# One of four history-weight blocks of tiles 3 to 7: exponential into SBUF, product on GpSimd

## What was changed

History blocks h = 13, 17, 21, 25 and 29 (the second block of tiles 3 to 7), whose slots are s = 7, 11, 15, 19 and 23, are handled another way. ScalarE reads their arguments from PSUM and writes the exponential into the place in `e_hist`; GpSimd multiplies there, in place, at the end of its gains of the slot; VectorE skips them. The waits count accordingly: TensorE may write the next block's arguments when ScalarE has read these, and the contraction waits for GpSimd too.

```diff
--- before.py
+++ after.py
@@ -142,6 +142,8 @@
     CATCH_UP, BLANK_SLOT, PAD_SLOT = NG4 + 1, 18, GROUPS - 6
     UNITS_AT = {s: (s + 5,) for s in range(CATCH_UP)} | {CATCH_UP: (CATCH_UP + 5, CATCH_UP + 6)} | {
         s: (s + 6,) for s in range(CATCH_UP + 1, UNITS_H - 6)}
+    POOLED_AT = {s: s + 6 for s in range(NG4 + 3, UNITS_H - 6, NG4)}
+    POOLED = tuple(POOLED_AT.values())
     LEAD_TURN, LEAD_DT, LEAD_OWN = 7, 9, 4
 
 
@@ -305,6 +307,7 @@
         u_done, uhi_done, ulo_done, wx_used = (
             sem(n) for n in ("u_done", "uhi_done", "ulo_done", "wx_used"))
         dth_done = sem("dth_done")
+        pool_weighted = sem("pool_weighted")
         first_soft, first_step, less_made = sem("first_soft"), sem("first_step"), sem("less_made")
         gate_done, g_raw, g_done = sem("gate_done"), sem("g_raw"), sem("g_done")
         feat_done, sq_done, ms_done, rms_done = (sem(n) for n in ("feat_done", "sq_done", "ms_done", "rms_done"))
@@ -343,6 +346,18 @@
             sem(n) for n in ("gu_done", "sg_done", "hf_done", "hhi_done", "hlo_done"))
         dp_done, out_block, res_done, out_done = (sem(n) for n in ("dp_done", "out_block", "res_done", "out_done"))
 
+
+        def by_vector(h):
+
+            return h - sum(1 for pooled in POOLED if pooled < h)
+
+        def weights_of(h):
+
+            d, j = divmod(h, 2 * HB)
+            tb, half = divmod(j, 2)
+            by_block = dtu_t[:, d % RT, tb, 2 * BLK * half:2 * BLK * (half + 1)].rearrange(
+                "p (r x) -> p r x", r=2).unsqueeze(2).broadcast_to([P, 2, NS, BLK])
+            return e_hist[h // 2 % RE][:, 2 * half:2 * half + 2], by_block
 
         def args_of(h):
 
@@ -693,8 +708,10 @@
                     elif h == 2:
                         pe.wait_ge(b_placed, BT)
                         pe.wait_ge(g_raw, 3)
+                    elif h - 1 in POOLED:
+                        pe.wait_ge(exp_done, h)
                     else:
-                        pe.wait_ge(weighted_done, {3: 2, 4: 3, 5: 4}.get(h, h))
+                        pe.wait_ge(weighted_done, {3: 2, 4: 3, 5: 4}.get(h, by_vector(h)))
                     for i in range(2):
                         r = slice(BLK * (2 * half + i), BLK * (2 * half + i + 1))
                         last = pe.matmul(args_of(h)[:, 512 * i:512 * (i + 1)], tail_dt[r, d % 2, P * tb:P * (tb + 1)],
@@ -703,7 +720,9 @@
 
                 def contract(d, tb):
 
-                    pe.wait_ge(weighted_done, 2 * HB * d + 2 * (tb + 1))
+                    pe.wait_ge(weighted_done, by_vector(2 * HB * d + 2 * (tb + 1)))
+                    if 2 * HB * d + 1 in POOLED:
+                        pe.wait_ge(pool_weighted, POOLED.index(2 * HB * d + 1) + 1)
                     if tb == 1 or d >= 1:
                         pe.wait_ge(tdtu_done, min(d + 2, DT))
                     elif d == 0:
@@ -741,7 +760,7 @@
                     pe.wait_ge(yg_done, d + 1)
                     if d == 0:
                         pe.wait_ge(wo_in, 16)
-                        pe.wait_ge(weighted_done, UNITS_H)
+                        pe.wait_ge(weighted_done, by_vector(UNITS_H))
                     for t in range(TM):
                         last = pe.matmul(op[t][:, :], yg[:, d, P * t:P * (t + 1)], wo[:, d, :], start=(d == 0),
                                          stop=(d == DT - 1))
@@ -1000,14 +1019,21 @@
                 def copy_turned(d):
                     act.wait_ge(tdtu_made, d + 1)
                     if d >= RT:
-                        act.wait_ge(weighted_done, 2 * HB * (d - RT + 1))
+                        act.wait_ge(weighted_done, by_vector(2 * HB * (d - RT + 1)))
+                        if 2 * HB * (d - RT) + 1 in POOLED:
+                            act.wait_ge(pool_weighted, POOLED.index(2 * HB * (d - RT) + 1) + 1)
                     act.activation(dtu_t[:, d % RT].rearrange("p b c -> p (b c)"), tp_dtu[d],
                                    ACT.Copy).then_inc(tdtu_done, 1)
 
                 def exponentials(h):
 
                     act.wait_ge(args_done, h + 1)
-                    act.activation(args_of(h), args_of(h), ACT.Exp).then_inc(exp_done, 1)
+                    made = args_of(h)
+                    if h in POOLED:
+                        act.wait_ge(contracted, (h // 2 - RE) // HB + 1)
+                        made = weights_of(h)[0]
+                    source = args_of(h).rearrange("p (r n x) -> p r n x", r=2, n=NS) if h in POOLED else args_of(h)
+                    act.activation(made, source, ACT.Exp).then_inc(exp_done, 1)
 
                 def decays(s):
 
@@ -1264,16 +1290,12 @@
 
                 def weighted(h):
 
-                    d, j = divmod(h, 2 * HB)
-                    tb, half = divmod(j, 2)
                     dve.wait_ge(exp_done, h + 1)
-                    dve.wait_ge(tdtu_done, d + 1)
+                    dve.wait_ge(tdtu_done, h // (2 * HB) + 1)
                     if h // 2 >= RE:
                         dve.wait_ge(contracted, (h // 2 - RE) // HB + 1)
-                    by_block = dtu_t[:, d % RT, tb, 2 * BLK * half:2 * BLK * (half + 1)].rearrange(
-                        "p (r x) -> p r x", r=2).unsqueeze(2).broadcast_to([P, 2, NS, BLK])
-                    dve.tensor_tensor(e_hist[h // 2 % RE][:, 2 * half:2 * half + 2],
-                                      args_of(h).rearrange("p (r n x) -> p r n x", r=2, n=NS), by_block,
+                    product, by_block = weights_of(h)
+                    dve.tensor_tensor(product, args_of(h).rearrange("p (r n x) -> p r n x", r=2, n=NS), by_block,
                                       ALU.mult).then_inc(weighted_done, 1)
 
                 def gate_y(d):
@@ -1356,7 +1378,8 @@
                             tail_sums(d)
                     mine = UNITS_AT.get(s, ())
                     for h in mine[:1]:
-                        weighted(h)
+                        if h not in POOLED:
+                            weighted(h)
                     if s == 2:
                         tail_sums(2)
                     read_group(s)
@@ -1489,6 +1512,13 @@
                     pool.tensor_tensor(gain[:, s % RG], dtu_o[:, d % 2:d % 2 + 1, :].broadcast_to([P, 4, OWN]),
                                        bb[:, 4 * g4:4 * g4 + 4, :], ALU.mult).then_inc(drive_done, 1)
 
+                def weighted_by_pool(h):
+
+                    pool.wait_ge(exp_done, h + 1)
+                    pool.wait_ge(tdtu_done, h // (2 * HB) + 1)
+                    product, by_block = weights_of(h)
+                    pool.tensor_tensor(product, product, by_block, ALU.mult).then_inc(pool_weighted, 1)
+
                 def enter(s):
 
                     d, g4 = divmod(s, NG4)
@@ -1508,6 +1538,8 @@
                         drive(s + 2)
                     if s + 1 < GROUPS and late_carry:
                         enter(s + 1)
+                    if s in POOLED_AT:
+                        weighted_by_pool(POOLED_AT[s])
                     if s == 0:
                         softplus_begin(pool, 2)
                     if s == 1:
```

## The computation

```python
dt = softplus(ts @ W_dt.T + b_dt)                     # (b, L, 1024)
A = -exp(A_log)                                        # (1024, 16)
state = state * exp(dt_t[..., None] * A) + (dt_t * u_t)[..., None] * B_t[:, None, :]
y_t = einsum('bdn,bn->bd', state, C_t)
```

## Where the time went without the edit

| what | before |
|---|---|
| median of 3 runs | 322.44 us (321.06 to 324.08) |
| profiled execution, its own time | 321.66 us |
| its span on the slowest core (core 1) | 319.5 us (the cores: 313.0 to 319.5) |
| busy: PE / DVE / ACT / POOL | 279.7 / 259.3 / 197.6 / 204.2 us |
| granted TensorE clock, mean of core 1 | 0.94 |
| history products on DVE (L1275) | 38.8 us, 32 of 1214 ns |
| history exponentials on ACT (L1010) | 32.3 us, 32 of 1010 ns |

### Profiler output for the unedited kernel

The page is one execution under the profiler, slowest core; times in us unless marked ns, Lnnn a source line. Parts: engine busy times, 40 slices in busy tenths (PEclk is TensorE's granted clock), DMA queues, the critical chain, the costliest instruction groups (busy, mean ns, idle before and its releaser), DMA issues.

```text
span 319.5 us, 4895 instructions; the slowest of 8 cores (313.0 to 319.5 us)
## 1 busy us (share of the span) xinstructions
PE 279.7 (88%) x1639; PEld 191.7 (60%) x1639; DVE 259.3 (81%) x320; ACT 197.6 (62%) x409; POOL 204.2 (64%) x196
## 2 busy tenths in 40 slices
PE   6799988889795998998989789689996789999994
PEld 2377745434461755665656456366654679888993
DVE  3599997977988689999998999994959697797732
ACT  3486667776995668597699984646705344444421
POOL 2286761487769719959499698645103577977850
PEclk9999999987997799997997989979997699999999
DMA  6934403699000000000000000000057216345101
GB/s 101 272 96 129 147 25 91 145 286 362 4 0 0 2 1 1 2 0 2 0 2 2 0 2 0 0 2 0 27 139 204 81 52 185 96 127 159 52 0 66
DMA packets 12320, 22.87 MB, mean 72 GB/s; under 512 B 2413, under 2 KB 3925, under 8 KB 12168
## 3 DMA queue, kind: packets, MB, share of 16 engines
q1 hardware_dynamic: 12296, 22.57, 25.4%
HBM read 21.60 MB, written 0.96 MB: 71 GB/s over the span
## 4 chain that ended last, share of the span: by engine, by line
PE 34%; DVE 23%; ACT 15%; issue 11%; POOL 9%; DMA 5%; SPq 3%; DVEq 0%; POOLq 0%; ACTq 0%
PE bank L736 8%; ACT bank L1023 5%; POOL gain L1489 4%; PE bank L700 4%; PE bank L51 4%; PE bank L714 4%; PE bank L52 4%; PE bank L53 4%; DVE bank L1288 3%; DVE xc L1199 3%; DMA x_raw<-x 2%; DVE e_hist L1275 2%; DVE q L1389 2%; DVE prod L1298 2%; ACT bank L1010 1%
## 5 line engine op out<-in xcount | busy, mean ns | idle before, releaser
L1288 DVE TENSOR_TENSOR_SCAN bank<-bank,gain 128x1024 f32<-128x1024 f32 x32 | 73.3, 2292 | 9.8 <-ACT bank L1023 6.3
L1489 POOL TENSOR_TENSOR gain<-dtu_o,bb 128x1024 f32<-128x1024 f32 x32 | 75.2, 2357 | 6.7 <-DVE bank L1288 6.5
L736 PE MATMUL bank<-prod,ident 128*128 128x256 f32 x256 | 69.0, 417 | 2.0 <-DVE prod L1298 2.0
L736 PEld LDWEIGHTS bank<-prod,ident 128*128 128x128 f32 x256 | 50.9, 205 | 25.5 <-DVE prod L1298 10.0
L1023 ACT ACTIVATE bank<-dt,a_neg 128x255 f32<-128x255 f32 x128 | 53.0, 463 | 0.0
L1275 DVE TENSOR_TENSOR e_hist<-bank,dtu_t 128x1024 f32<-128x1024 f32 x32 | 38.8, 1214 | 11.7 <-ACT bank L1010 11.3
L700 PE MATMUL bank<-a_diag,tail_dt 32*128 32x512 f32 x128 | 36.4, 660 | 10.4 <-DVE e_hist L1275 10.2
L1010 ACT ACTIVATE bank<-bank 128x1024 f32<-128x1024 f32 x32 | 32.3, 1010 | 18.3 <-PE bank L700 18.3
L1298 DVE TENSOR_TENSOR prod<-bank,cc 128x1024 f32<-128x1024 f32 x32 | 38.9, 1214 | 0.6
L1537 POOL TENSOR_TENSOR wg_lo<-q,wg_hi 128x512 fp32r<-128x512 f32 (+1 forms) x14 | 17.0, 1225 | 23.6 <-ACT wg_hi L1120 23.5
L51 PE MATMUL bank<-xt_hi,wg_hi 128*128 128x256 f32 (+1 forms) x88 | 25.5, 290 | 1.5 <-DVE xt_lo L1409 1.5
(11 more groups left out here) (201 smaller groups left out, 601.3 us busy)
## 6 DMA issues: line engine op xcount, KB each, us to landing
wraw<-w_in SPq DMA_DIRECT2D x16, 256.0 KB, 4.5
q<-qw_gu SPq DMA_DIRECT2D x12, 256.0 KB, 3.7
bb<-bc_scratch SPq DMA_DIRECT2D x4, 512.0 KB, 8.4
cc<-bc_scratch SPq DMA_DIRECT2D x4, 512.0 KB, 13.0
wo<-w_out SPq DMA_DIRECT2D x1, 2048.0 KB, 18.9
q_late<-qw_gu SPq DMA_DIRECT2D x8, 256.0 KB, 3.8
q_late<-qw_d SPq DMA_DIRECT2D x6, 256.0 KB, 4.2
x_raw<-x SPq DMA_DIRECT2D x4, 256.0 KB, 7.2
```

Source lines behind the costliest of these rows:

```text
L736: last = pe.matmul(yp, ident[:, :], prod[:, s % RP, n, :], start=False, stop=(g4 == NG4 - 1 and n == 3))
L1288: dve.tensor_tensor_scan(state[s % 2], state[s % 2], gain[:, s % RG].rearrange("p n t -> p (n t)"), 0.0, ALU.mult, ALU.add).then_inc(h_don ...
L1489: pool.tensor_tensor(gain[:, s % RG], dtu_o[:, d % 2:d % 2 + 1, :].broadcast_to([P, 4, OWN]), bb[:, 4 * g4:4 * g4 + 4, :], ALU.mult).then_ ...
```

## Forecast, written ahead of the run

No single engine was taken to set the pace; a tile of four slots takes 20.7 us. Terms summed to about 0 per tile, with 0.1 us gain allowed, 0.5 us in all: 321.9 us, range 318.0 to 326.5 us.

## Timing with the edit

New time over old: 0.9941, so faster.

| what | before | after |
|---|---|---|
| median of 20 runs each | 322.98 us | 321.22 us |
| ratio, 95% interval | | 0.9941 (0.9918 to 0.9965) |
| profiled execution, its own time | 321.66 us | 321.74 us |
| its longest span | 319.5 us (core 1) | 320.0 us (core 0) |
| busy DVE / POOL | 259.3 / 204.2 us | 254.8 / 215.9 us |

The kernel is 0.6% faster, 1.9 us at the ratio, after VectorE lost 5 products of 1.2 us and GpSimd gained 5 of 2.35 us. Ratios, and means over executions, leave out those in the chip's slower state (four of the twenty after, at 332 to 345 us). The two profiled executions are as long as each other, so the gain isn't to be read from their spans. It has to be looked for slot by slot.

What follows compares the result with a forecast made beforehand.

Steps and rivals of the forecast that it cites:

- VectorE's freed 1.2 us a tile turns into idle time ahead of the tile's first scan: At the first scan of a tile, which waits for carry and decays: 1.23 us, 6.2 us in all, become VectorE idle time.
- GpSimd's product fits its hole: Between carry's entry and softplus add on GpSimd: a 2.36 us product fits, with 0.2 to 0.4 us to spare.
- ScalarE's write to SBUF costs next to nothing: ScalarE's exponential written to SBUF: may cost 0.05 us, in a stretch where ScalarE waits for the carry.
- The rest of the loop ... is unchanged: Rest of each tile: two slots of VectorE, arguments, sums, contraction and carry stay as they were; sum about 0 per tile.
- 0.1 us of gain per tile: Allowance in each tile for reads that come earlier, 0.5 us in all.

## Afterwards

### Why the prediction was nearly right

The forecast was 321.9 us with 318.0 to 326.5 us: a gain of about half a microsecond at most. Measured were 321.22 us beside 322.98 us, and the ratio 0.9941 is a gain of 1.9 us. The result within 1% was given the highest chance, and came. The nearly right total is in part luck: most of the gain was not in the forecast, and the time it started from was the median of three runs, 0.5 us under that of twenty.

The main cause of the outcome, that five products of 1.2 us less on VectorE moved the time by only 0.6%, is that VectorE was not what the tiles waited for. A tile is 128 channels: four slots, each with one scan of VectorE. The main cause of the small gain, as far as it can be shown, is where TensorE's clock is low at the end of the stage.

- **That VectorE's freed 1.2 us a tile turns into idle time ahead of the tile's first scan** was right for the tiles' length. The scan waits for ScalarE's decays, and they for the carry. Its idle time went from 0.51 to 1.80 us, and tiles take 20.7 or 19.6 us before and after. With GpSimd's five products left out too, the kernel measured 0.9943 of before, the same as with them (0.9941). That such a scan never waits for VectorE was read from one tile and is not so everywhere: ahead of the scan of group 12 VectorE had not idled on any core. There the scan came 0.27 us earlier with the change, and the next slot took 0.26 us longer, so nothing was left of it.
- **That GpSimd's product fits its hole** was right in three tiles, with 0.6 us left where I had reckoned 0.2 to 0.4 us, and close in the fourth, with 0.3 us left on seven cores and an overrun of 0.54 us on one. That cost about 0.13 us. The product took 2.35 us, not more than GpSimd's gains, which are of the same size (2.36 us). Made twice, it overran the hole by 1.87 us in a tile, and the kernel took 335.16 us in one run.
- **That ScalarE's write to SBUF costs next to nothing** was right: 1.02 us for 1.01 us.
- **"The rest of the loop ... is unchanged", with 0.1 us of gain per tile** was the step that failed. At the end of the stage it changed. TensorE may start the arguments of the next history block as soon as ScalarE has read the bank, and VectorE's read of the group comes 1.2 us earlier. So TensorE ends its work of slot 23 earlier by 0.48 us, counted from the scan of group 24, and idles 2.48 us instead of 2.00 us ahead of its next arguments, those of block 31. The granted clock then falls to 0.50 there, where VectorE sets the pace, and is back at 1.00 when the contraction of the last tile (tile 7) comes. Before, it fell on the contraction and the sums ahead of it. The low stretch is twice as long after the change, 6.7 instead of 3.4 us, and still costs less, for VectorE's slots 24 to 26 take the same 4.79, 4.45 and 3.53 us beside it. The contraction takes 1.95 instead of 2.56 us, and the first scan of tile 7 comes 1.0 us earlier, counted from the scan before it: the slot ahead of it (the one of group 27) takes 6.15 to 6.89 us instead of 7.77 us. That is the largest part of the gain that the two traces show. With TensorE's arguments held back to their old time and all else changed, the slot took 7.77 us again on seven of eight cores, and the kernel measured 0.9964 of before (0.9928 to 1.0001). With the early arguments alone, the read not earlier, the slot took 7.77 to 7.84 us on all cores, and the ratio was 1.0014 (0.9980 to 1.0048). Both halves are needed to bring the fall of the clock forward to slot 24.
- **Not foreseen at all** was some 0.4 us outside the spans: time less longest span is 2.2 us in the kernel before and in the one with the early arguments alone, where GpSimd does what it did, and 1.8 us in every kernel with an instruction more on GpSimd. What it is, no run shows.

What stays open: 1.0 and 0.4 us make 1.4 us of the 1.9 us, and the interval of the ratio, 1.1 to 2.6 us, holds both. There are signs that the one slot is not all. With the arguments held back the mean of the eight cores' spans was still 0.9 us under that of the kernel before (316.7 and 317.6 us). With the change at blocks 13, 17, 21 and 25 alone the kernel measured 0.9959 (0.9922 to 0.9995) with that slot long on five of eight cores, and with block 29 alone 0.9971 (0.9938 to 1.0005). How the gain divides isn't settled. In single executions the clock falls at different places from core to core, and one trace is one draw of eight.

### What to carry to other kernels

Before work is moved off a busy engine, ask what the instruction behind it waits for: VectorE was busy for 91% of the stage (120 to 230 us) and yet 6 us less of work shortened no tile. Work goes for nothing into an engine's hole only up to the hole's edge, so measure the hole between the instruction that opens it and the one that ends it, in each tile: here it was 2.9 us in three tiles and down to 1.8 us in the fourth. And where TensorE idles in each round of a loop, a small shift of its work can move the place where its clock falls; look at which matmuls the low clock hits, and whether something waits for them.

### What the runs showed of the hardware

The granted clock sets the two lengths that tiles have. In the kernel before, timeline of core 3 and then of core 1, the same eight matmuls (sums of the slot of group 13) and the contraction behind them:

```profile
145.88 1.99 PE L736 MATMUL bank<-prod,ident 128*128 128x256 f32 x8
...
147.81 1.95 PE L714 MATMUL bank<-e_hist,b_pad 128*32 128x128 f32 x64
```

```profile
147.42 3.10 PE L736 MATMUL bank<-prod,ident 128*128 128x256 f32 x8
...
150.44 2.48 PE L714 MATMUL bank<-e_hist,b_pad 128*32 128x128 f32 x64
```

The clock of the eight matmuls' stretches is 1.00 and 0.62. The sums take 1.11 us and the contraction 0.53 us longer, and of that 1.16 us arrives in VectorE's scans: from the scan of group 13 to that of group 17 it is 19.57 us on core 3 and 20.72 us on core 1. So a term that looks like fixed work on the chain is partly clock, and differs between cores of one run.

GpSimd's product of two SBUF operands took 2.34 to 2.35 us in all five places, beside VectorE's read and scan, which have one operand in PSUM. From the figures of the Trainium skill ("GPSIMD Engine Reference", section 3.1: about 2.6 cycles an element for two inputs, at 1.2 GHz) the estimate is 2.2 us for 1024 elements; the measured time is some 0.13 us above it. The Trainium skill says on the same page (section 8) that GpSimd contends with VectorE's instructions of two SBUF inputs. The trace agrees. In the kernel before, core 1, a product of 128x256 took GpSimd 1.17 us when it started together with VectorE's tail sum, and 0.72 us when it did not:

```profile
165.16 0.67 DVE L1262 TENSOR_TENSOR_SCAN tail_dt<-one,dt 128x256 f32<-128x256 f32 x1
165.17 1.17 POOL L375 TENSOR_TENSOR dtu_h<-dt,u 128x256 f32<-128x256 f32 x1
...
167.86 0.72 POOL L389 TENSOR_TENSOR dtu_o<-dt,u 128x256 f32<-128x256 f32 x1
```
